# A chain of four small layers on one core: K of the graph attentions spread by VectorE, a quarter of V by DMA, label sums by halves

## The chip, the core and the metric

The kernel runs on one core of a Trainium2 chip. TensorE (PE) multiplies, VectorE (DVE) and ScalarE (ACT) do the elementwise work, GpSimd (POOL) helps with copies and small powers, SyncE (SP) issues DMA transfers. The metric is the device time of one execution in microseconds (us), lower is better.

## The reference

The input x has 32 sequences of 32 rows and 128 features, float32. Four layers follow each other:

```python
x = L0(x, cond, cond)      # keep half of the channels by score, then a drop mask, rescaled
x = L1(x, cond, ...)       # layer norm + modulation, attention of 16 heads (8 wide), gate; then an MLP (GELU), gate
x = L2(x, cond, mask, ...) # self_feat = [x, q] @ W_self; two graph attentions, A and A transposed; x + relu(sum)
x = L3(x, cond, ...)       # RMS norm + FiLM, attention with one head, projection; then an MLP (GELU)

# one graph attention (L2), 16 heads, keys and values are the first 20 rows:
kv  = self_feat[:, :20]
qh  = (self_feat @ Wq.T + bq).reshape(B, N, H, dh);  kh = (kv @ Wk.T + bk).reshape(B, 20, H, dh)
aff = einsum('bnhd,bmhd->bnhm', qh, kh) / sqrt(dh)
aff = where(A.sum(-1) > 0, aff, NEG) + (A @ w_bias + b_bias)     # "label sums": over 11 labels
out = einsum('bnhf,hgf->bnhg', einsum('bnhm,bmf->bnhf', softmax(aff), kv), Wout) + bout
```

## The kernel before

The rows are cut into four chunks (c = 0 to 3) of 8 sequences or 256 rows, and each chunk goes through the same stages. Each engine has one instruction stream. In which order it takes the stages of the chunks stands in a table written out by hand: `STAGES` lists an engine's stages for one chunk, `TURNS` says by a digit whose chunk's next stage comes, and `s` takes the next of `SHARED`, the work that belongs to no chunk or to all. `turns(engine)` joins the three. Semaphores alone keep the data right.

Attention is numbered a = 0 (layer 1), 1 and 2 (the graph attentions), 3 (layer 3). For a = 0, 1, 2:

- `qkv`: TensorE forms Q and K transposed and V by rows in the two PSUM banks of the chunk (halves `a_lo`, `a_hi`, `b_lo`, `b_hi` of 256 columns). In the kernel before Q goes to `b_lo`, K to `b_hi`, V to `a_lo`.
- ScalarE takes Q out (`qT`, L510) and K (`kx`, L520). In kx, K is spread: four copies for the four heads r of a group of 32 partitions, each times a mask column that is one on the partitions of that head alone. That makes four instructions for each chunk and attention, 128x160 for a = 1, 2 (20 keys of 8 sequences).
- VectorE takes V out (`vS`, L736). From vS it is put into `vb`, block by block along the diagonal, 16 blocks for each chunk (4 by b4, a sequence within 128 rows, times 4 by r). POOL copies them (L442), 32x64 each; for a = 2 the half from b4 = 2 on is moved by SP with DMA (L343, 8 transfers of 8 KB for each chunk).
- `scores`: TensorE multiplies kx with qT (L1025); VectorE adds the edge bias (L760), takes the maximum (L768) and subtracts it (L772); ScalarE takes exp in place (L530); TensorE transposes (L1038), ScalarE takes that out (L534), and `values` multiplies with vb (L1057). vb also holds flag columns, so each product brings the sum of the weights. VectorE divides (L788, L792) into `y`.
- `rel`: TensorE adds self_feat and the two attentions through Wout, folded into V's weights, in PSUM (L1151 to L1158); VectorE adds the positive part to x (L882).

Ahead of the graph attentions `x1t` transposes x, `rowsum` and `self` form self_feat. The MLP of layer 1 (`up0`, `down0`, L1067 and L1082, with GELU on ScalarE, L540) of later chunks is interleaved with the graph attentions of the earlier ones. `edge` sums the labels on TensorE near 16 to 24 us (L1101, for all four chunks at once, three groups of rows one after the other); ScalarE spreads the result later (`edgeb`, L593). POOL also computes the root of each norm (`rstd`, L415) and adds the bias to y (`ysum`, L449). `gates`, `zsel`, `mods`, `films` are gates and modulations.

Of the kernel before, what the change touches and what calls it, by code (L numbers as in the profile page):

```python
# [24 lines left out]
ALU = mybir.AluOpType  # L25
# [4 lines left out]
P = 128  # L30
# [21 lines left out]
BY_POOL = 2  # L52
# [8 lines left out]
def _ordinals(*names):  # L61
# [13 lines left out]
            ("x1t", 0), ("self", 0), *_parts("qkv1", 3), *_parts("qkv2", 3), *_parts("exp1", PAIRS), *_parts("turn1", PAIRS),  # L75
# [4 lines left out]
            ("rowsum", 0), ("v1", 0), ("v2", 0), *_parts("soft1", PAIRS + 2), *_parts("values1", 2),  # L80
# [3 lines left out]
    "pool": [("rstd0", 0), *_parts("v0", 4), ("rstd1", 0), *_parts("v1", 4), *_parts("v2", 2), ("ysum", 0), ("rstd2", 0), ("rstd3", 0)],  # L84
# [3 lines left out]
SHARED = {"pe": [("edge", 0), ("edge", 1), ("edge", 2)],  # L88
# [51 lines left out]
def build(nc, x, cond, condT, adjT, wblk_d, cols, w1, w2, w3, consts, selT_d, rows, brows, out):  # L140
    ctx = ExitStack()
    with ctx:
# [65 lines left out]
        kbias = sb("kbias", [P, 3, R])  # L208
# [20 lines left out]
        kx = [per_chunk("kx0_", [P, CB, R, S]), per_chunk("kx1_", [P, CB, R, NONGT])]  # L229
# [8 lines left out]
        pT = [kx[0][c][:, :, :, :].rearrange("p (i g) r k -> p i (g r k)", i=PAIRS) for c in range(NC)]  # L238
# [60 lines left out]

        def value_block(a, c, b4, r):  # L300
# [10 lines left out]
        def _(sp):  # L311
# [41 lines left out]
        def _(pool):  # L353
# [36 lines left out]
            for a, kb in enumerate((colof("bk1"), colof("bk2", 0), colof("bk2", 1))):  # L390
                pool.tensor_scalar(kbias[:, a, :], rmask, kb, None, ALU.mult)
# [78 lines left out]
        def _(act):  # L470
# [32 lines left out]
            def evac_qkv(a, part, c):  # L503
# [41 lines left out]
            def stage(name, i, c):  # L545
# [58 lines left out]
        def _(dve):  # L604
# [14 lines left out]
            def edge_bias(part):  # L619
# [3 lines left out]
                if part in (0, 2):  # L623
                    dve.wait_ge(edge_mm, 1)
# [622 lines left out]
```

## Time and profile before

| what | value |
|---|---|
| time, median of 3 runs | 151.61 us (151.02 to 152.68) |
| profiled execution, its time | 151.82 us |
| profiled execution, its span | 150.0 us |
| busy share of the span: PE, DVE, ACT, POOL | 89%, 75%, 71%, 45% |
| copies of POOL into vb (L442) | 160 |
| instructions of ScalarE on kx (L520) | 48 |
| transfers vb<-vS by SP | 32 |

The span is the time from the first to the last instruction of the profiled execution; 1.8 us of its time lie around it. Times in the rows are us from the span's start. The granted clock of TensorE is full throughout.

### The profile page before, as it was taken

The page shows a single profiled execution, that of the slowest core. Times are in us where ns is not written, and L with a number is a line of the kernel's source. Part 1 is how long each engine was busy: PE and PEld are TensorE (multiplying, and loading weights), DVE is VectorE, ACT ScalarE, POOL GpSimd, SP SyncE. Part 2 cuts the span into 40 slices and gives each one's busy share as a digit, 9 for nine tenths or more (in the row PEclk, how much of TensorE's full clock was granted, in tenths as well). Part 3 has the DMA queues.
Part 4 walks back from the last instruction along what each step waited for, and adds up shares of the span by engine and source line. Part 5 has one row for each costly group of instructions (what it writes and reads, how often), then busy time and mean ns, then how long its engine had stood idle before and what let it go on. Part 6 is the DMA issues. An engine that isn't in the chain of part 4 may idle for free.

```text
span 150.0 us, 5700 instructions
## 1 busy us (share of the span) xinstructions
PE 133.3 (89%) x2268; PEld 109.0 (73%) x2268; DVE 112.5 (75%) x400; ACT 105.8 (71%) x226; POOL 67.7 (45%) x228
## 2 busy tenths in 40 slices
PE   7999968788789999999899899896799778989992
PEld 4887856576567888898688786774588566767992
DVE  0588699999699797542483799988799999999331
ACT  2994975799795999999999998443472222894540
POOL 3078874277758701116007888888800512030100
DMA  4999977877740000000200111110000000000004
GB/s 140 295 335 280 398 74 36 44 51 43 40 20 0 4 4 0 2 0 5 17 0 7 13 16 13 17 14 6 4 4 7 0 0 4 0 0 0 4 0 140
DMA packets 14572, 7.64 MB, mean 51 GB/s; under 512 B 9873, under 2 KB 13522, under 8 KB 14546
## 3 DMA queue, kind: packets, MB, share of 16 engines
q1 hardware_dynamic: 13810, 6.99, 27.2%
q8 instruction: 18, 0.29, 0.8%
q10 hardware_dynamic: 736, 0.30, 0.7%
q14 instruction: 8, 0.07, 0.1%
HBM read 5.44 MB, written 0.52 MB: 40 GB/s over the span
## 4 chain that ended last, share of the span: by engine, by line
DVE 29%; ACT 18%; POOL 13%; issue 12%; PE 10%; POOLq 0%; DVEq 0%
POOL vb L442 12%; ACT pr L540 4%; PE bank L1082 4%; ACT kx L520 4%; ACT edgeb L593 3%; DVE pr L772 3%; PE bank L1067 2%; DVE p L843 2%; DVE mx L768 2%; DVE xm L727 2%; DVE st L689 2%; DVE y L792 2%; DVE xn L712 2%; DVE xm L731 2%; DVE rs L788 1%
## 5 line engine op out<-in xcount | busy, mean ns | idle before, releaser
L442 POOL COPY vb<-vS 32x64 f32<-32x64 f32 x160 | 39.8, 249 | 26.9 <-issue 17.3
L415 POOL TENSOR_TENSOR rstd<-var,half 128x2 f32<-128x2 f32 x16 | 11.2, 703 | 37.4 <-DVE var L701 25.4
L520 ACT ACTIVATE kx<-bank,kbias,cst 128x160 f32<-128x160 f32 (+1 forms) x48 | 21.1, 534 | 0.0
L534 ACT ACTIVATE kx<-bank 128x512 f32<-128x512 f32 x24 | 13.6, 597 | 7.0 <-PE bank L1038 6.9
L540 ACT ACTIVATE pr<-bank,col 128x256 f32<-128x256 f32 x32 | 13.8, 480 | 6.1 <-PE bank L1067 6.1
L530 ACT ACTIVATE pr<-pr 128x320 f32<-128x320 f32 (+1 forms) x24 | 12.1, 527 | 7.7 <-DVE pr L772 7.6
L1038 PE MATMUL bank<-cst,pr 128*128 128x128 f32 x96 | 14.3, 281 | 0.6 <-ACT pr L530 0.6
L1025 PE MATMUL bank<-kx,qT 32*32 32x80 f32 (+1 forms) x768 | 12.5, 246 | 2.2 <-issue 1.1
L510 ACT ACTIVATE qT<-bank,bqs 128x256 f32<-128x256 f32 x16 | 7.5, 477 | 8.8 <-PE bank L995 8.8
L1025 PEld LDWEIGHTS bank<-kx,qT 32*32 32x32 f32 x768 | 9.4, 103 | 5.2 <-issue 3.0
L1057 PE MATMUL bank<-vb,kx 128*32 128x36 f32 x768 | 11.1, 201 | 1.4 <-ACT kx L534 0.6
L1038 PEld LDWEIGHTS bank<-cst,pr 128*128 128x128 f32 x96 | 10.4, 141 | 2.4 <-ACT pr L530 1.0
L1057 PEld LDWEIGHTS bank<-vb,kx 128*32 128x32 f32 x768 | 8.8, 111 | 4.4 <-issue 2.9
L916 PE MATMUL bank<-cst,xn 128*128 128x128 f32 x32 | 6.5, 286 | 4.8 <-DVE xn L712 2.0
L760 DVE TENSOR_TENSOR pr<-bank,edgeb 128x320 f32<-128x320 f32 x16 | 7.2, 484 | 3.8 <-PE bank L1025 3.7
L1082 PE MATMUL bank<-w1s,pr 128*128 128x128 f32 x64 | 9.1, 278 | 0.3 <-ACT pr L540 0.3
L923 PE MATMUL bank<-spin 128*128 128x256 f32 x28 | 8.5, 451 | 1.0 <-POOL spin L363 1.0
L916 PEld LDWEIGHTS bank<-cst,xn 128*128 128x128 f32 x32 | 3.8, 141 | 7.1 <-DVE xn L709 2.7
L1067 PE MATMUL bank<-xm,w3s 128*128 128x256 f32 x32 | 8.5, 389 | 0.3 <-DVE xm L731 0.2
L1067 PE MATMUL bank<-xm,w1s 128*128 128x256 f32 x32 | 8.8, 386 | 0.0
L1082 PEld LDWEIGHTS bank<-w1s,pr 128*128 128x128 f32 x64 | 8.2, 191 | 0.8 <-ACT pr L540 0.5
L1082 PE MATMUL bank<-w3s,pr 128*128 128x128 f32 x64 | 8.3, 275 | 0.0
(186 smaller groups left out, 325.3 us busy)
## 6 DMA issues: line engine op xcount, KB each, us to landing
pr<-in_adjT SPq DMA_DIRECT2D x2, 512.0 KB, 6.6
gates<-gaten SPq DMA_DIRECT2D x32, 32.0 KB, 4.1
w1s<-in_w SPq DMA_DIRECT2D x1, 768.0 KB, 10.2
w3s<-in_w SPq DMA_DIRECT2D x1, 640.0 KB, 11.7
vb<-vS SPq DMA_DIRECT2D x32, 8.0 KB, 2.3
out<-xres SPq DMA_DIRECT2D x4, 128.0 KB, 1.9
w2s<-in_w SPq DMA_DIRECT2D x1, 448.0 KB, 12.6
w1s<-in_w SPq DMA_DIRECT2D x1, 384.0 KB, 4.8
```

What stands on the lines that cost most here:

```text
L415: pool.tensor_tensor(rstd[c][:, :], var[c][:, :], half[:, :], ALU.pow).then_inc(pool_did[c], 1)
L442: pool.tensor_copy(*value_block(int(name[-1]), c, i, r)).then_inc(vb_pool[c], 1)
L520: last = act.activation(kx[i][c][:, :, r, 0:kn], b_hi[c][:, 0:CB * kn].rearrange("p (b k) -> p b k", k=kn), ACT.Identity, bias=kbias[:, a, ...
L530: act.activation(v, v, ACT.Exp).then_inc(exp_done[c], 1)
L534: act.activation(pT[c][:, i, :], bank[c][i][:, :], ACT.Copy).then_inc(pt_in[c], 1)
L540: act.activation(hid[c][:, i, :], quarter[(i + 2) % 4][c], ACT.Gelu, bias=colof(name, i)).then_inc(gelu_done[c], 1)
L916: last = pe.transpose(dst[:, P * t:P * t + P], src(t), ident)
L1025: last = pe.matmul(bank[c][j // 2][slot:slot + S, R * kn * g:R * kn * (g + 1)], qT[i][c][rows4, S * b:S * b + S], kx[i][c][rows4, b, :, 0: ...
L1038: last = pe.transpose(bank[c][i][:, P * g:P * g + P], w[c][:, i, g, :, :].rearrange("p r k -> p (r k)"), ident)
L1057: last = pe.matmul(bank[c][h][S * b4:S * b4 + S, at:at + VW], pT[c][:, h, P * group + slot:P * group + slot + S], vb[buf(a)][c][:, b4, t, ...
L1067: last = pe.matmul(quarter[(i + 2) % 4][c], w("w1", i), xm[c][:, :], start=True, stop=True)
L1082: last = pe.matmul(b_lo[c][:, P * t:P * t + P], hid[c][:, i, P * t:P * t + P], w("w2", i), start=False, stop=((i, t) == (MLP - 1, T - 1)))
```

## The change

- K of the graph attentions (a = 1, 2) is spread by VectorE in one instruction, `(K + bk) * mask`, 128x640 from PSUM (new stages `k1`, `k2`, function `expand_keys`), in place of four on ScalarE. For a = 0 ScalarE goes on as before. The layout of kx has r ahead of the sequence now. The biases of a = 1, 2 need no table of their own (`kbias` is smaller).
- For a = 1, 2 Q goes to `a_lo` and V to `b_lo`. K and V of a = 2 wait until those of a = 1 are taken out, Q of a = 2 only for Q of a = 1.
- For a = 1 the last quarter of V (b4 = 3) is moved by SP: four transfers for each chunk. SP takes the chunks in the order `SPREAD`.
- The label sums are formed by halves: chunks 0 and 1 first (all three groups), then chunks 2 and 3, each with a signal of its own; the turn of chunk 3 in PSUM is guarded accordingly.
- `TURNS` is new for all four engines, from the start on.

```diff
-BY_POOL = 2
+BY_POOL = {1: 3, 2: 2}
...
-            ("x1t", 0), ("self", 0), *_parts("qkv1", 3), *_parts("qkv2", 3), *_parts("exp1", PAIRS), *_parts("turn1", PAIRS),
+            ("x1t", 0), ("self", 0), ("qkv1", 0), ("qkv2", 0), *_parts("exp1", PAIRS), *_parts("turn1", PAIRS),
...
-            ("rowsum", 0), ("v1", 0), ("v2", 0), *_parts("soft1", PAIRS + 2), *_parts("values1", 2),
+            ("rowsum", 0), ("k1", 0), ("v1", 0), ("k2", 0), ("v2", 0), *_parts("soft1", PAIRS + 2), *_parts("values1", 2),
...
-SHARED = {"pe": [("edge", 0), ("edge", 1), ("edge", 2)],
+SPREAD = ((1, 0), (1, 1), (2, 0), (2, 1), (1, 2), (1, 3), (2, 2), (2, 3))
+
+SHARED = {"pe": _parts("edge", 2),
...
-    "pool": "ss02ss3s10 0011022112 203s333s12 300011ss00 1220221320 3331013322 113203123",
+    "pool": "sss02s3s10 0s10011212 s223033s31 23010110s0 0333022321 0313122212 03123",
...
-            for c in CH:
-                sp.wait_ge(v_in[c], 3)
-                for b4 in range(BY_POOL, BT):
+            for a, c in SPREAD:
+                sp.wait_ge(v_in[c], a + 1)
+                if a == 2:
+                    sp.wait_ge(vb_dma[c], 16 * R * (BT - BY_POOL[1]))
+                for b4 in range(BY_POOL[a], BT):
                     for r in range(R):
-                        sp.dma_start(*value_block(2, c, b4, r)).then_inc(vb_dma[c], 16)
+                        sp.dma_start(*value_block(a, c, b4, r)).then_inc(vb_dma[c], 16)
...
-                    act.wait_ge(qkv_mm[c], 3 * a + 2)
-                    act.activation(qT[i][c][:, :], b_lo[c], ACT.Identity,
+                    act.wait_ge(qkv_mm[c], 3 * a + (1 if a in (1, 2) else 2))
+                    act.activation(qT[i][c][:, :], a_lo[c] if a in (1, 2) else b_lo[c], ACT.Identity,
...
+            def expand_keys(a, c):
+
+                dve.wait_ge(qkv_mm[c], 3 * a + 3)
+                dve.wait_ge(ld_const, 16)
+                dve.scalar_tensor_tensor(
+                    out=keys(a, c).rearrange("p r b k -> p r (b k)"),
+                    in0=b_hi[c][:, 0:CB * NONGT].unsqueeze(1).to_broadcast([P, R, CB * NONGT]),
+                    scalar=colof("bk2", a - 1), in1=rmask.unsqueeze(2).to_broadcast([P, R, CB * NONGT]),
+                    op0=ALU.add, op1=ALU.mult).then_inc(k_in[c], 1)
...
                         if a == 2:
-                            pe.wait_ge(k_in[c], a)
+                            pe.wait_ge(q_in[c], a)
...
                 elif part == 1:
+                    if a == 2:
+                        pe.wait_ge(k_in[c], a)
+                        pe.wait_ge(v_in[c], a)
...
-                            kx[i][c][rows4, b, :, 0:kn], start=True, stop=True)
+                            keys(a, c)[rows4, :, b, :], start=True, stop=True)
...
-                    pe.wait_ge(adj_float, i + 1)
-                    for cc in CH:
-                        even = S * (1 - cc % 2)
+                    for g, rows in enumerate(GROUPS):
+                        if i == 0:
+                            pe.wait_ge(adj_float, g + 1)
+                        for k in range(2):
+                            cc, even = 2 * i + k, S * (1 - k)
```

What the new tables do shows at three places. In the names the last digit is the chunk; `kx0_`, `vS0_`, `vb0_` belong to graph attention 1 and `kx1_`, `vS1_`, `vb1_` to graph attention 2.

VectorE from the last turn of layer 1's MLP input on, where V of chunks 0 and 1 is taken out. Before:

```order
L731 TENSOR_TENSOR xm3<-xm3,mods 128x256
L809 TENSOR_TENSOR xres1<-xm1,xres1 128x256
L736 COPY vS0_0<-bank0_0 128x256
L736 COPY vS1_0<-bank0_0 128x256
L877 SCALAR_TENSOR_TENSOR zsel1<-bank1_1,selTb 96x256
L803 TENSOR_TENSOR xm2<-bank2_1,gates 128x256
L809 TENSOR_TENSOR xres2<-xm2,xres2 128x256
L760 TENSOR_TENSOR pr20<-bank0_0,edgeb0 128x16x20
```

And now:

```order
L739 TENSOR_TENSOR xm3<-xm3,mods 128x256
L897 SCALAR_TENSOR_TENSOR zsel1<-bank1_1,selTb 96x256
L751 SCALAR_TENSOR_TENSOR kx0_0<-bank0_1,col,cst 128x640
L744 COPY vS0_0<-bank0_1 128x256
L751 SCALAR_TENSOR_TENSOR kx1_0<-bank0_1,col,cst 128x640
L751 SCALAR_TENSOR_TENSOR kx0_1<-bank1_1,col,cst 128x640
L744 COPY vS0_1<-bank1_1 128x256
L744 COPY vS1_0<-bank0_1 128x256
L751 SCALAR_TENSOR_TENSOR kx1_1<-bank1_1,col,cst 128x640
L821 TENSOR_TENSOR xm2<-bank2_1,gates 128x256
L827 TENSOR_TENSOR xres2<-xm2,xres2 128x256
L778 TENSOR_TENSOR pr20<-bank0_0,edgeb0 128x16x20
```

K and V of chunk 1 stand in front of the first edge bias of chunk 0 (`pr20`), where V of chunk 1 stood behind its softmax; four K spreads are in this stretch, and the other four follow between the first `y` of chunk 0 and its `rel`.

POOL, the copies into vb from the first V of graph attention 1 to the bias add of chunk 0. Before:

```order
L442 COPY vb0_0<-vS0_0 32x8x8 x12
L442 COPY vb0_1<-vS0_1 32x8x8 x8
L420 COPY vb1_2<-band 128x32x4
L420 COPY vb1_3<-band 128x32x4
L442 COPY vb0_0<-vS0_0 32x8x8 x4
L442 COPY vb1_0<-vS1_0 32x8x8 x4
L442 COPY vb0_1<-vS0_1 32x8x8 x4
L442 COPY vb0_2<-vS0_2 32x8x8 x8
```

And now:

```order
L450 COPY vb0_0<-vS0_0 32x8x8 x4
L450 COPY vb0_1<-vS0_1 32x8x8 x4
L450 COPY vb0_0<-vS0_0 32x8x8 x4
L450 COPY vb0_1<-vS0_1 32x8x8 x8
L450 COPY vb0_0<-vS0_0 32x8x8 x4
L428 COPY vb1_3<-band 128x32x4
L450 COPY vb1_0<-vS1_0 32x8x8 x8
L450 COPY vb0_3<-vS0_3 32x8x8 x12
L457 TENSOR_TENSOR y0_0<-y0_0,bout 128x256
L450 COPY vb0_2<-vS0_2 32x8x8 x8
```

V of chunks 0 and 1 is copied in turns, V of chunk 3 is done ahead of the bias add of chunk 0, and V of chunk 2 behind it.

SP, the transfers from vS to vb. Before:

```order
L335 DMA gates<-gaten 32x1x256 x32
L343 DMA vb1_0<-vS1_0 32x8x8 x8
L343 DMA vb1_1<-vS1_1 32x8x8 x8
L343 DMA vb1_2<-vS1_2 32x8x8 x8
L343 DMA vb1_3<-vS1_3 32x8x8 x8
```

And now:

```order
L342 DMA gates<-gaten 32x1x256 x32
L352 DMA vb0_0<-vS0_0 32x8x8 x4
L352 DMA vb0_1<-vS0_1 32x8x8 x4
L352 DMA vb1_0<-vS1_0 32x8x8 x8
L352 DMA vb1_1<-vS1_1 32x8x8 x8
L352 DMA vb0_2<-vS0_2 32x8x8 x4
L352 DMA vb0_3<-vS0_3 32x8x8 x4
L352 DMA vb1_2<-vS1_2 32x8x8 x8
L352 DMA vb1_3<-vS1_3 32x8x8 x8
```

The four transfers of chunk 2 for graph attention 1 stand behind 24 others, each waiting in line for what is in front.

## Rows read from the trace of the kernel before

**Rows 1.** The chain that ended last, shares of the span by line (page).

```profile
POOL vb L442 12%; ACT pr L540 4%; PE bank L1082 4%; ACT kx L520 4%; ACT edgeb L593 3%; DVE pr L772 3%; PE bank L1067 2%; DVE p L843 2%; DVE mx L768 2%; DVE xm L727 2%; DVE st L689 2%; DVE y L792 2%; DVE xn L712 2%; DVE xm L731 2%; DVE rs L788 1%
```

**Rows 2.** Busy time by stage, all engines.

```profile
core 0: us, PE busy (x) PEld busy (x) DVE busy (x) ACT busy (x) POOL busy (x), PEclk, DMA share, GB/s
...
57.70:66.40 8.70, 8.44 (x59) 7.48 (x58) 5.06 (x18) 8.53 (x23) 1.11 (x2) 1.00 0.00 1
66.40:82.90 16.50, 15.90 (x224) 13.59 (x223) 7.30 (x19) 16.03 (x41) 6.42 (x28) 1.00 0.09 7
82.90:97.90 15.00, 14.04 (x443) 11.11 (x443) 13.51 (x39) 12.25 (x31) 12.31 (x46) 1.00 0.18 14
97.90:137.60 39.70, 34.09 (x731) 27.14 (x724) 36.59 (x157) 19.14 (x39) 14.13 (x37) 1.00 0.03 4
```

**Rows 3.** POOL in order of time: start, us, instructions, idle before.

```profile
66.99 3.41 POOL L442 COPY vb<-vS 32x64 f32<-32x64 f32 x12 [4.74 <-issue]
78.36 2.25 POOL L442 COPY vb<-vS 32x64 f32<-32x64 f32 x8 [7.96 <-issue]
...
81.38 13.95 POOL L442 COPY vb<-vS 32x64 f32<-32x64 f32 x44
```

**Rows 4.** ScalarE in order of time, one K of graph attention 1.

```profile
63.74 1.63 ACT L520 ACTIVATE kx<-bank,kbias,cst 128x160 f32<-128x160 f32 x4
65.22 0.89 ACT L540 ACTIVATE pr<-bank,col 128x256 f32<-128x256 f32 x2
```

**Rows 5.** VectorE in order of time.

```profile
33.64 1.28 DVE L772 TENSOR_TENSOR pr<-bank,mx 128x512 f32<-128x512 f32 x2
34.84 1.28 DVE L768 TENSOR_REDUCE mx<-bank 128x16 f32<-128x512 f32 x2
...
39.26 0.43 DVE L736 COPY vS<-bank 128x256 f32<-128x256 f32 x1 [1.34 <-PE bank L1003]
...
84.13 0.25 DVE L788 RECIPROCAL rs<-bank 128x16 f32<-128x16 f32 x1
...
87.78 0.89 DVE L760 TENSOR_TENSOR pr<-bank,edgeb 128x320 f32<-128x320 f32 x2
88.59 0.87 DVE L768 TENSOR_REDUCE mx<-pr 128x16 f32<-128x320 f32 x2
...
97.86 0.43 DVE L882 SCALAR_TENSOR_TENSOR xres<-bank,xres 128x256 f32<-128x256 f32 x1 [0.23 <-PE bank L1158]
```

**Rows 6.** SP's issues from vS to vb: durations (ns) and landing.

```profile
L343 SPq DMA_DIRECT2D vb<-vS x32: 585/612/1722, 68.6 to 99.2; - x32
...
DMA to landing us min/median/max: 1.8/2.3/3.3
...
80.57 1.24 SPq L343 DMA_DIRECT2D vb<-vS  x2
```

**Rows 7.** TensorE in order of time.

```profile
78.71 0.61 PE L1003 MATMUL bank<-w2s,xm 128*128 128x128 f32 x4
79.16 0.59 PE L1138 MATMUL bank<-xm,ones 128*96 128x256 f32 x2
79.59 0.59 PE L1142 MATMUL bank<-xm,w2s 128*128 128x256 f32 x2
...
80.52 0.43 PE L995 MATMUL bank<-xm,w2s 128*128 128x160 f32 x2
80.79 0.27 PE L1146 MATMUL bank<-zsel,qselfb 96*128 96x256 bf16 x1
...
82.89 0.47 PE L1057 MATMUL bank<-vb,kx 128*32 128x36 f32 x32
...
117.08 0.86 PE L1057 MATMUL bank<-vb,kx 128*32 128x36 f32 x64 [0.34 <-ACT kx L534]
```

**Rows 8.** A copy of POOL in the chain, and VectorE at that time.

```profile
93.05 0.53 POOL vb L442
...
93.00 0.48 DVE L772 TENSOR_TENSOR pr<-pr,mx 128x320 f32<-128x320 f32 x1
```

More of the change, by code:

```diff
@@ L207, in build @@
         ones96 = sb("ones96", [P, PARTS * B])
-        kbias = sb("kbias", [P, 3, R])
+        kbias = sb("kbias", [P, R])
         half = sb("half", [P, T])
@@ L236, in build @@
         mx = per_chunk("mx", [P, PAIRS, G * R])
-        pT = [kx[0][c][:, :, :, :].rearrange("p (i g) r k -> p i (g r k)", i=PAIRS) for c in range(NC)]
+        pT = [kx[0][c][:, :].rearrange("p (i w) -> p i w", i=PAIRS) for c in range(NC)]
         rs = per_chunk("rs", [P, 2, T * 2 * R])
@@ L298, in buf, with keys @@
             return 0 if a in (0, 1) else 1
+        def keys(a, c):
+            kn = keys_of(a)
+            return kx[buf(a)][c][:, 0:R * CB * kn].rearrange("p (r b k) -> p r b k", r=R, k=kn)
         def value_block(a, c, b4, r):
@@ L389, in _ @@
             pool.wait_ge(ld_const, 16)
-            for a, kb in enumerate((colof("bk1"), colof("bk2", 0), colof("bk2", 1))):
-                pool.tensor_scalar(kbias[:, a, :], rmask, kb, None, ALU.mult)
+            pool.tensor_scalar(kbias[:, :], rmask, colof("bk1"), None, ALU.mult)
             pool.tensor_scalar(bqs[:, 0:1], colof("bq1"), 1.0 / DH, None, ALU.mult)
@@ L519, in evac_qkv @@
                 for r in (2 * part - 2, 2 * part - 1):
-                    last = act.activation(kx[i][c][:, :, r, 0:kn],
+                    last = act.activation(keys(a, c)[:, r, :, :],
                                           b_hi[c][:, 0:CB * kn].rearrange("p (b k) -> p b k", k=kn),
-                                          ACT.Identity, bias=kbias[:, a, r:r + 1], scale=rmask[:, r:r + 1])
+                                          ACT.Identity, bias=kbias[:, r:r + 1], scale=rmask[:, r:r + 1])
                 if part == 2:
@@ L623, in edge_bias @@
                 if part in (0, 2):
-                    dve.wait_ge(edge_mm, 1)
+                    dve.wait_ge(edge_mm, half + 1)
                     at[half]["noedge"] = step(
@@ L1046, in values @@
                     pe.wait_ge(zeroed, 1 if a == 0 else 1 + NC)
-                    pe.wait_ge(vb_pool[c], R * (BT * (a + 1) if a < 2 else 2 * BT + BY_POOL))
-                    if a == 2:
-                        pe.wait_ge(vb_dma[c], 16 * R * (BT - BY_POOL))
+                    pe.wait_ge(vb_pool[c], R * (BT + sum(BY_POOL[k] for k in range(1, a + 1))))
+                    if a > 0:
+                        pe.wait_ge(vb_dma[c], 16 * R * sum(BT - BY_POOL[k] for k in range(1, a + 1)))
                 pe.wait_ge(pt_in[c], PAIRS * a + h + 1)
@@ L1094, in stage @@
                 elif name == "edge":
[L1095 removed]
                     if i == 0:
                         pe.wait_ge(ld_wblk, 16)
[L1098 to L1106 removed]
+                    for g, rows in enumerate(GROUPS):
[3 more added lines that the diff above has]
+                            cc, even = 2 * i + k, S * (1 - k)
+                            last = pe.matmul(edge_sum[i], wblk[0:rows, g, even:even + P],
+                                             adjf[g][0:rows, CW * cc:CW * cc + CW],
+                                             start=(g == 0 and k == 0), stop=(g == len(GROUPS) - 1 and k == 1))
+                    last.then_inc(edge_mm, 1)
                 elif name in ("turn_x0", "turn_x1", "turn_x2", "turn_x3"):
```

46 lines of the change are left out of this document (21 added, 25 removed).

## The prediction

> **What bounds the kernel now.** I read the chain that ended last first, then the stages, then the queue that the chain names. The chain [rows 1] gives POOL's copies into vb (L442) 12% of the span, the largest share of any line, and ScalarE's kx (L520) 4%. By stage [rows 2] the picture splits. From 57.7 to 82.9 us ScalarE is busy for 24.56 of 25.2 us, TensorE for 24.34, VectorE for only 12.36. From 82.9 to 97.9 VectorE has 13.51 of 15.0 and TensorE 14.04. From 97.9 to 137.6 VectorE has 36.59 of 39.7 and sets the time. POOL [rows 3] copies for chunk 0 from 66.99, stands for 7.96 us because the V of chunk 1 isn't there, and from 78.36 runs with hardly a gap: 44 copies in 13.95 us, then more. So three things lie within a microsecond or two of each other in the middle: ScalarE's work (it delivers x and K late), POOL's copies, and behind both TensorE, which has hardly any free time. A change that frees the first two finds the third at once.
>
> **What the change takes away.** ScalarE loses 32 instructions of 128x160 (eight K, four each). They follow each other at 0.37 us (63.74 to 65.22 is four) [rows 4], so 32 x 0.37 = 11.8 us. POOL loses 16 copies: twelve of them took 3.41 us, 44 took 13.95, so 0.28 to 0.32 each [rows 3], 4.6 to 5.1 us in all. Two tiny kbias instructions near 10 us go too, and nothing waits for them.
>
> **What it adds to VectorE.** Eight scalar_tensor_tensor of 128x640 from PSUM, a form that the trace doesn't have. 128x512 from PSUM step at 0.60 us (33.64 to 34.84 is two), 128x320 at 0.40 (87.78 to 88.59 is two) [rows 5]. It can't be below the first nor, I think, above two of the second: 0.60 to 0.80, and the slope between the two rows gives 0.73. So 5.8 us (4.8 to 6.4). Four of the eight stand in front of the softmax of chunks 0 and 1, where VectorE has some 13 us free [rows 2]; they cost nothing as long as that cover is there. The other four stand between the first `y` of chunk 0 and the add of `rel` of chunk 0, where it isn't.
>
> The Trainium skill (VectorE: DVE Perf Modes, The TRN2 errata) prices an instruction with a PSUM source at 120 cycles plus one for each element at 0.96 GHz. That would be an estimate of 0.79 us for 640 elements, and the forecast below would be 0.2 us later for the four that count.
>
> **What it adds to SP.** 16 transfers more, 48 in place of 32, and in an order of its own: four for each of chunks 0 and 1, then eight and eight for graph attention 2, and only then chunks 2 and 3. An issue takes 0.61 us at the median, 0.59 to 1.72. Eight go out ahead of 80.57; the 24 from there to the last one at 99.2 make 23 steps in 18.6 us, so 0.81 each. A transfer lands 2.3 us after its issue [rows 6]. With the first V ready at about 67, chunk 2's four are issued after 24 others: 67 + 28 x 0.81 + 2.3 = 92.0, chunk 3's by 95.2, the last of all by 67 + 48 x 0.81 + 2.3 = 108.2. TensorE takes up the products for chunks 2 and 3 right behind `rel` of chunk 0, at about 95 and 98 by the sum below, and the last one, now at 117.08 [rows 7], near 115: in time, but by three microseconds only for the first two.
>
> **What moves.** K lies in kx by the head first now, so TensorE reads a score's right side in four runs of 20 or 32 columns instead of one. The K product reads xm in such runs already, 160 columns in 0.27 us (80.52 to 80.79 [rows 7]), in step with 0.43 for 256 in one run: I cost it at nothing. The label sums by halves and the new order at the start leave VectorE's work up to the first gate as it was, and VectorE is the busy engine there. Chunk 0 comes earlier, other chunks later. I take 0 for this part, between a gain of 1.5 us (VectorE's stall of 1.34 us ahead of 39.26 [rows 5] and small ones) and a loss of 1. In the middle, chunk 1's x1 is turned ahead of part of the MLP of chunks 2 and 3, so that V of chunk 1 comes right behind V of chunk 0, some 10 us before its old place: POOL's stall of 7.96 us is filled. Before the first product with vb of chunk 0 TensorE now has less to do: V of chunk 2 (0.45), the two products of rowsum of chunk 3 (0.43 each) and K of chunk 2 (0.27) come behind it [rows 7], 1.6 us.
>
> **The sum**, against the profiled execution (151.82 us, of which 150.0 are span; the median of the runs is 151.61):
> - First product with vb of graph attention 1, chunk 0: at 82.89 now [rows 7]. Minus 1.6 us of work in front, minus the 0.86 us that TensorE stands idle between 57.7 and 82.9 [rows 2]: 80.4. ScalarE can't be late there, it has 11.8 us less. The first `y` follows 0.6 us later: 81.0 (now 84.13, since VectorE had other work in front of it).
> - From there to the add of `rel` of chunk 0 VectorE takes 13.73 us now (84.13 to 97.86 [rows 5]). It gets four K (2.92) and a V copy (0.34) and loses a maximum and two subtractions of 128x320 (1.20): +2.06. Idle time of 1.2 us in it is used up. So 14.6 us, and the add is at 95.6 in place of 97.86.
> - The rest, 97.86 to 150.0, has the same instructions in nearly the same order and VectorE bounds most of it: unchanged.
> - Total: -2.3 us. 147.7 us of span, 149.5 for such an execution, and **149.3 us** against the median.
>
> **Rivals.**
> - *TensorE runs solid to `rel`.* If VectorE keeps up, TensorE's order alone decides; in the three stages from 57.7 to 97.9 it stands idle 1.8 us by its busy time, and more by its steps, since a matmul's modelled end reaches over small gaps. Counting steps I get about 5 us of free time. `rel` would be at 92.9 and the time 146.6. For it: ScalarE's 11.8 us are large. Against it: VectorE's 14.6 us between `y` and `rel`. Chance 0.2.
> - *The gain is eaten.* VectorE's K spread stands in a fixed queue: K of graph attention 2 of chunk 0 waits for the V product of the same pass and holds back K and V of chunk 1. If POOL also stays in step with the chain (it has 28 copies and the bias add, some 9 to 10 us, between V of chunk 3 at about 85 and the product for chunk 2 at about 95), the middle ends where it ended. 151.6, chance 0.2.
> - *SP's queue becomes the chain, and it is slower.* The last transfer lands at 67 + 48p + 2.3, with p the pitch of an issue. It is late for graph attention 2 of chunk 3, whose product stands at 117.08 now, from p = 1.0 us. Each 0.1 us more costs 4.8 us: at 1.1 the time is 156.4. For it: 48 issues in a row, half of them of a form with waits, and single issues of up to 1.72 us [rows 6]. Against it: the median of 0.61 and 0.81 on the mean. Chance 0.1.
> - *VectorE holds up POOL.* A copy of POOL steps at 0.28 us in a quiet stretch, but the one at 93.05 takes 0.53, and it starts while VectorE subtracts a maximum from SBUF to SBUF (93.00, 0.48) [rows 8]. If each K spread stopped POOL for its own 0.73 us, the four behind `y` would put 2.9 us on POOL's 9 to 10, and `rel` and all behind it would come 2.3 us later than in the sum: no gain, 151.6. I count it in the second rival. The Trainium skill (SBUF — State Buffer, SBUF: two separate sides) has such a rule: VectorE with two SBUF inputs and POOL lock one port pair, and the loser is blocked for the whole instruction. K comes from PSUM and only the mask from SBUF, so by that rule these eight don't block; the stretched copy agrees with it, as the subtraction has both inputs in SBUF.
>
> **How the numbers follow.** Chances: the forecast (148 to 150.5) 0.5, the better case 0.2, no change 0.2, slower 0.1. The range leaves out half of the better case's far end and the slow rival: 146.0 to 152.0. It takes in the unknowns: the K spread at 0.60 or 0.80 (-0.5, +0.3), the start (-1.5, +1). About 1% is what a measurement of this kernel can tell from no change, 1.5 us: faster by more than that (under 150.1) 0.64, within it 0.25, slower 0.11.
>
> **What would show it.** In the changed kernel's profile: K spread of 0.6 to 0.8 us a step on VectorE; ScalarE with idle time between 60 and 90; POOL's stall at 70 gone, but a new one of some us ahead of V of chunk 3, near 80; the first product with vb of chunk 0 at 80 to 81; VectorE without idle time from there to `rel` at 95 to 96; SP's issues at under 1 us, the last one near 107; from `rel` to the end 52 us. Wrong would be the forecast if `rel` came before 93.5 or after 97, if the start moved by over 1 us, or if the stretch behind `rel`, which I took as given, grew: there the last V of chunks 2 and 3 comes by SP's queue just in time.

## The result, and the profile after

The changed kernel takes **150.28 us** (median of 6, 149.71 to 151.55); the kernel before took 152.69 us in the same comparison (6, 151.02 to 154.0). The ratio is **0.9895, 95% interval 0.9855 to 0.9934**. (The ratio leaves out disturbed runs; the two medians alone are 2.4 us apart.) The forecast was 149.3 us, and by its own -2.3 us a ratio of 0.985: right in sign, and just outside the interval, the ratio's gain of 1.05% being two thirds of it. Three later comparisons of the same two kernels gave 0.9836 (0.9798 to 0.9874), 0.9862 (0.9807 to 0.9917) and 0.984 (0.9789 to 0.989). Over all executions the medians are 150.11 us (24) against 152.43 us (65), 2.3 us apart.

The profiled execution took 149.71 us with a span of 147.9, against 151.82 and 150.0. The chain of the changed kernel by engine and by line (page), which answers to [rows 1]:

```profile
PE 41%; DVE 25%; ACT 11%; issue 4%; DVEq 0%
PE bank L1091 8%; PE bank L1106 8%; PE bank L1062 4%; PE bank L1081 4%; PE bank L1049 3%; PE bank L1015 2%; ACT kx L528 2%; ACT pr L538 2%; PE bank L936 2%; DVE xm L735 2%; PE bank L1027 2%; DVE xm L739 2%; DVE st L697 2%; DVE p L861 2%; DVE pr L778 2%
```

POOL's 12% are gone and ScalarE's kx shrank; TensorE leads with 41% of the span. Busy time in three stages, cut at the first product with vb of chunk 0 and at `rel` of chunk 0 (compare [rows 2]):

```profile
core 0: us, PE busy (x) PEld busy (x) DVE busy (x) ACT busy (x) POOL busy (x), PEclk, DMA share, GB/s
57.70:80.10 22.40, 22.27 (x263) 18.66 (x261) 15.91 (x41) 13.51 (x33) 9.00 (x32) 1.00 0.09 7
80.10:96.50 16.40, 15.35 (x450) 12.89 (x450) 14.96 (x39) 11.11 (x25) 9.89 (x35) 1.00 0.19 15
96.50:147.90 51.40, 44.08 (x800) 35.24 (x798) 41.24 (x172) 22.85 (x48) 12.51 (x29) 1.00 0.08 15
```

TensorE is busy for 22.27 of 22.4 us and then for 15.35 of 16.4: 1.2 us of idle time in 38.8. Before it had 1.8 us in 40.2 [rows 2].

The first gate (VectorE's product with `gates` for chunk 0), before and after:

```profile
42.63 0.42 DVE L803 TENSOR_TENSOR xm<-bank,gates 128x256 f32<-128x256 f32 x1
```

```profile
42.00 0.42 DVE L821 TENSOR_TENSOR xm<-bank,gates 128x256 f32<-128x256 f32 x1
```

VectorE in order of time, answering to [rows 5]: the K spreads (L751), V copies (L744), the first `y` (81.55) and `rel` (L902).

```profile
66.26 0.88 DVE L751 SCALAR_TENSOR_TENSOR kx<-bank,col,cst 128x640 f32<-128x640 f32 x1 [2.14 <-PE bank L1027]
69.04 1.68 DVE L751 SCALAR_TENSOR_TENSOR kx<-bank,col,cst 128x640 f32<-128x640 f32 x2 [1.57 <-PE bank L1027]
70.64 0.75 DVE L744 COPY vS<-bank 128x256 f32<-128x256 f32 x2
72.19 0.88 DVE L751 SCALAR_TENSOR_TENSOR kx<-bank,col,cst 128x640 f32<-128x640 f32 x1 [0.81 <-PE bank L1027]
...
81.55 0.24 DVE L806 RECIPROCAL rs<-bank 128x16 f32<-128x16 f32 x1
...
83.06 0.89 DVE L751 SCALAR_TENSOR_TENSOR kx<-bank,col,cst 128x640 f32<-128x640 f32 x1
...
90.96 0.87 DVE L751 SCALAR_TENSOR_TENSOR kx<-bank,col,cst 128x640 f32<-128x640 f32 x1
...
96.50 0.42 DVE L902 SCALAR_TENSOR_TENSOR xres<-bank,xres 128x256 f32<-128x256 f32 x1
```

Two K spreads step from 69.04 to 70.64: 0.80 us each, and not the 0.73 of the sum. An estimate by the Trainium skill's formula (VectorE: DVE Perf Modes, The TRN2 errata), 120 cycles plus one for each of the 640 elements at 0.96 GHz, is 0.79 us; the trace agrees.

TensorE in order of time ([rows 7]): the first product with vb, the waits up to `rel`'s last product (95.76), and two stops behind it.

```profile
80.10 0.47 PE L1081 MATMUL bank<-vb,kx 128*32 128x36 f32 x32
...
90.56 1.09 PE L1062 MATMUL bank<-cst,pr 128*128 128x128 f32 x8 [0.50 <-ACT pr L538]
...
95.76 0.70 PE L1181 MATMUL bank<-y,cst 128*128 128x256 f32 x2 [0.55 <-DVE y L810]
...
99.81 0.22 PE L1049 MATMUL bank<-kx,qT 32*32 32x80 f32 x1 [1.27 <-issue]
...
103.85 0.36 PE L1049 MATMUL bank<-kx,qT 32*32 32x80 f32 x13 [0.90 <-issue]
```

POOL ([rows 3]) and SP ([rows 6]):

```profile
67.59 1.10 POOL L450 COPY vb<-vS 32x64 f32<-32x64 f32 x4 [8.03 <-issue]
71.17 6.54 POOL L450 COPY vb<-vS 32x64 f32<-32x64 f32 x20 [2.48 <-issue]
...
85.54 3.89 POOL L450 COPY vb<-vS 32x64 f32<-32x64 f32 x12 [4.53 <-issue]
```

```profile
L352 SPq DMA_DIRECT2D vb<-vS x48: 585/611/1460, 67.6 to 104.2; - x48
...
DMA to landing us min/median/max: 1.8/1.9/3.1
```

POOL's stall of 7.96 us ahead of V of chunk 1 [rows 3] is down to 2.48, and a new one of 4.53 stands ahead of V of chunk 3. SP's 48 issues make 47 steps in 36.6 us, 0.78 each, and none of these transfers is waited for.

### The profile page after: what moved, and what is told of

Same layout as the page of the kernel before. It is cut to its first block, busy times and chain, and to the rows that moved or that the text cites. A ratio compares the mean times of both kernels' runs of the same rounds, so it can differ in the third digit from the quotient of the medians.

```text
span 147.9 us, 5686 instructions
## 1 busy us (share of the span) xinstructions
PE 133.6 (90%) x2268; PEld 107.9 (73%) x2268; DVE 119.2 (81%) x408; ACT 94.6 (64%) x194; POOL 64.8 (44%) x210
## 4 chain that ended last, share of the span: by engine, by line
PE 41%; DVE 25%; ACT 11%; issue 4%; DVEq 0%
PE bank L1091 8%; PE bank L1106 8%; PE bank L1062 4%; PE bank L1081 4%; PE bank L1049 3%; PE bank L1015 2%; ACT kx L528 2%; ACT pr L538 2%; PE bank L936 2%; DVE xm L735 2%; PE bank L1027 2%; DVE xm L739 2%; DVE st L697 2%; DVE p L861 2%; DVE pr L778 2%
## 5 line engine op out<-in xcount | busy, mean ns | idle before, releaser
L450 POOL COPY vb<-vS 32x64 f32<-32x64 f32 x144 | 37.0, 257 | 25.9 <-issue 17.6
L1049 PE MATMUL bank<-kx,qT 32*32 32x80 f32 (+1 forms) x768 | 13.0, 247 | 2.6 <-issue 2.2
L751 DVE SCALAR_TENSOR_TENSOR kx<-bank,col,cst 128x640 f32<-128x640 f32 x8 | 7.0, 881 | 4.5 <-PE bank L1027 4.5
L1091 PE MATMUL bank<-xm,w1s 128*128 128x256 f32 x32 | 9.4, 389 | 0.0
L1106 PE MATMUL bank<-w1s,pr 128*128 128x128 f32 x64 | 8.4, 278 | 0.1
L1106 PEld LDWEIGHTS bank<-w3s,pr 128*128 128x128 f32 x64 | 7.9, 192 | 0.4
L528 ACT ACTIVATE kx<-bank,kbias,cst 128x256 f32<-128x256 f32 x16 | 8.0, 576 | 0.0
```

What stands on the lines that cost most here:

```text
L450: pool.tensor_copy(*value_block(int(name[-1]), c, i, r)).then_inc(vb_pool[c], 1)
L528: last = act.activation(keys(a, c)[:, r, :, :], b_hi[c][:, 0:CB * kn].rearrange("p (b k) -> p b k", k=kn), ACT.Identity, bias=kbias[:, r:r ...
L1049: last = pe.matmul(bank[c][j // 2][slot:slot + S, R * kn * g:R * kn * (g + 1)], qT[i][c][rows4, S * b:S * b + S], keys(a, c)[rows4, :, b, ...
L1091: last = pe.matmul(quarter[(i + 2) % 4][c], w("w1", i), xm[c][:, :], start=True, stop=True)
L1106: last = pe.matmul(b_lo[c][:, P * t:P * t + P], hid[c][:, i, P * t:P * t + P], w("w2", i), start=False, stop=((i, t) == (MLP - 1, T - 1)))
```

## The experiments

Each was timed beside the kernel before; "rel" is the VectorE add of chunk 0. I use 150.1 us for the changed kernel. Where a TensorE row is shown, the bracket behind it gives the idle time before it and what ended it.

**K by ScalarE again**, for all chunks and for chunks 2 and 3 alone. A helper `spread(a, c)` chooses the old way, with the old PSUM halves and their waits, so that more than the K instructions goes back to what it was:

```diff
+                    if a in (1, 2) and not spread(a, c):
+                        evac_qkv(a, 1, c)
+                        evac_qkv(a, 2, c)
                     return
...
             def expand_keys(a, c):
+                if not spread(a, c):
+                    return
```

> The new orders stay, but K of the graph attentions is spread by ScalarE again: after each Q four instructions of 128x160, and Q, K and V in the PSUM halves of before. ScalarE gets 32 x 0.37 = 11.8 us more, VectorE 8 x 0.80 = 6.4 us less. Theory of the prediction (ScalarE's late K held the middle): ScalarE has 2.54, 1.63 and 3.38 us idle between 62 and 75 us, in which six groups of four (8.9 us) don't fit; the first product with vb of chunk 0 goes from 80.1 back to 82 or later, VectorE gives back at most 3.2 us behind it, and the time is 0.5 to 1.5 us above the changed kernel. Rival (VectorE between the first y and rel is what counts, and the order brought the gain): the time is 1 to 2.5 us below the changed kernel.

> Only chunks 2 and 3 have their K spread by ScalarE again (16 instructions, 5.9 us), chunks 0 and 1 stay with VectorE. By the sum of the prediction the four spreads behind the first y stand on VectorE's path with 0.80 each: rel of chunk 0 would come at 93.5 to 95 in place of 96.50, and the time falls by 1.5 to 3 us. Rival: TensorE's order sets rel anyway, or K of chunks 2 and 3 is now late from ScalarE; rel within 0.7 us of 96.5 and the time within 0.7 us of the changed kernel.

All on ScalarE: **158.29 us** (ratio 1.0378, 1.0339 to 1.0416). Chunks 2 and 3 alone: **155.44 us** (1.0209, 1.0163 to 1.0256). TensorE's waits, all on ScalarE:

```profile
67.22 1.10 PE L1023 MATMUL bank<-xm,w2s 128*128 128x256 f32 x4 [1.71 <-ACT kx L535]
...
71.66 0.67 PE L1023 MATMUL bank<-xm,w2s 128*128 128x256 f32 x2 [1.48 <-ACT kx L535]
...
92.91 0.93 PE L1059 MATMUL bank<-kx,qT 32*32 32x80 f32 x64 [2.87 <-ACT kx L535]
...
99.29 0.88 PE L1072 MATMUL bank<-cst,pr 128*128 128x128 f32 x6 [1.55 <-ACT pr L545]
```

and for chunks 2 and 3 alone:

```profile
90.03 0.91 PE L1059 MATMUL bank<-kx,qT 32*32 32x80 f32 x64 [2.87 <-ACT kx L535]
...
95.72 1.10 PE L1072 MATMUL bank<-cst,pr 128*128 128x128 f32 x8 [1.12 <-ACT pr L545]
```

The mechanism stood (the first product with vb went to 82.81 in the first one), the price did not: eight us in place of at most 1.5. All six of its executions have a mean clock of 0.966 to 0.989, so a part of the eight is the clock. The second expectation failed outright. VectorE had 3.2 us less to do, and `rel` still came at 101.23. TensorE waited for K and then for the exponentials that queue behind K on ScalarE. The first two waits, for Q of graph attention 2, come from the old halves, which must be free of K first; what K's instructions would cost without them wasn't run. ScalarE was not full: in the second kernel it was busy for 15.55 of the 19.84 us between the first `y` and `rel`. So its free time was there, but not at the place where K stands in its queue.

**All of V of graph attention 1 by POOL** (`BY_POOL = {1: 4, 2: 2}`, the fourth quarter right behind the third, no transfers for a = 1).

> The last quarter of V of graph attention 1 is copied by POOL again (16 copies, 4.6 us, right behind the third quarter), and SP has 32 transfers. Theory: the copies for chunks 0 and 1 fall into POOL's idle time of 4.53 us ahead of 85.54 and cost nothing, those of chunks 3 and 2 push the bias add of chunk 0 from 89.5 to 90.7 and the end of V of chunk 2 by 2.3 us, close to where TensorE wants it: 0 to 1 us slower than the changed kernel. Rival (a quarter of V by SP was needed for the gain): V of chunk 0 is late as well, the first product with vb is at 82 or later, and the time is 1.5 us or more above.

**151.04 us** (0.9901, 0.9868 to 0.9935), 0.9 us above the changed kernel. Its first product with vb:

```profile
81.14 0.47 PE L1082 MATMUL bank<-vb,kx 128*32 128x36 f32 x32 [0.96 <-POOL vb L428]
```

The size is the theory's, the place is the rival's: V of chunk 0 was late by 1 us, since its copies stand in turns with chunk 1's.

**Work and order taken apart.** Old work in the new tables (K by ScalarE, all V by POOL, label sums whole), new work in the old tables (each K spread right in front of the V copy of its pass), and only the label sums undone. Undone means: all four chunks at once, at the later of the two places, where chunks 2 and 3 stood. This is the edit for the label sums:

```diff
                     if i == 0:
-                        pe.wait_ge(ld_wblk, 16)
+                        return
+                    pe.wait_ge(ld_wblk, 16)
...
-                        for k in range(2):
+                        for cc in CH:
...
-                    last.then_inc(edge_mm, 1)
+                    last.then_inc(edge_mm, 2)
```

> The new orders with the work as before: K by ScalarE, all of graph attention 1's V by POOL, label sums for all chunks at once (where the sums of chunks 2 and 3 stood). The new order alone. With K by ScalarE in the new order the time was 158.3 us, with all V by POOL 151.0 against 150.1. If the costs add up: 159 us. If POOL's copies hide behind the late ScalarE, as they should where ScalarE is the one that is waited for: 158 us, as without them. Rival: the new order is good by itself and only the place of K in ScalarE's queue was bad; then under 155, which these numbers already speak against.

> The order tables of before with the new work: K by VectorE right in front of each V copy, a quarter of V by SP, label sums by halves. The new work alone. By the mechanism of the prediction ScalarE's 11.8 us come free at once, but V of chunk 1 stays behind the softmax of chunk 0, so POOL's stall stays; the four K spreads of chunks 1 to 3 fall into VectorE's busy stretch. I expect 150.5 to 152.5 us, most of the gain gone. Rival (the work brings the gain, the order little): 150 us, as the changed kernel.

> Only the label sums are undone: TensorE forms them for all four chunks at once, at the place in its order where chunks 2 and 3 stood. With K by ScalarE, V by POOL and whole sums the first gate was at 49.4 us, with K by ScalarE alone at 41.3. Theory: the sums by halves are what lets VectorE form the bias of chunks 0 and 1 early, and the new start order needs that: first gate at 48 to 50 us, the time 7 to 9 us above the changed kernel. Rival (POOL's longer queue or the mix was the cause): under 2 us. The prediction had counted this part at nothing, between -1.5 and +1.

Old work, new order: **167.36 us** (1.0969, 1.0911 to 1.1027). New work, old order: **157.35 us** (1.0323, 1.0264 to 1.0383). Label sums whole: **158.32 us** (1.0395, 1.0348 to 1.0441). The first is off my number by 8 us, which is about the label sums' price, as the third shows: over the changed kernel, K by ScalarE costs 8.2 us, V by POOL 0.9, the whole label sums 8.2, and all three together 17.3. In the third TensorE stands still early and the first gate is at 50.33 us in place of 42.00:

```profile
21.36 0.69 PE L936 MATMUL bank<-cst,xn 128*128 128x128 f32 x2 [3.70 <-DVE xn L717]
...
23.13 6.86 PE L1126 MATMUL bank<-pr,wblk 128*128 128x256 f32 x24
32.62 1.04 PE L1015 MATMUL bank<-xm,w1s 128*128 128x256 f32 x2 [2.63 <-DVE xm L739]
```

```profile
30.02 0.43 DVE L634 TENSOR_SCALAR noedge<-bank 64x256 f32<-64x256 f32 x1 [7.70 <-PE bank L1126]
```

VectorE waits 7.70 us for the sums with its later work queued behind (in the changed kernel this instruction starts at 22.40 without a wait). Part of this price is the clock. While TensorE stood idle for 3.70 us the granted clock fell to the lower of its two levels (1.2 GHz, 0.50 in the rows), and it was partly there again later; in the changed kernel it is full there:

```profile
20.00:24.00 4.00, 2.64 (x8) 2.00 (x9) 2.09 (x11) 0.99 (x1) 2.97 (x5) 0.50 0.60 54
32.00:36.00 4.00, 3.38 (x12) 2.92 (x13) 2.95 (x11) 1.45 (x4) 0.74 (x1) 0.61 0.84 37
```

The 24 label sums took 6.86 us here, where 12 take 2.86 in the changed kernel, and the products from 32.62 to 36.36 took 3.7, where the same ones take about 2.1. So, as an estimate from these rows, up to 2.7 of the 8.3 us at the gate are the clock. All six executions of this kernel have a mean clock of 0.946 to 0.967, and those of the old work in the new order 0.938 to 0.958. Whole sums at the earlier of the two places were not run, so the price is that of sums that are whole and late.

The second kernel was expected to lose most of the gain; it is 5 us slower than the kernel before. In it K of graph attention 2 waits for two VectorE instructions, which the old table places behind other work:

```profile
67.89 0.51 PE L1026 MATMUL bank<-xm,w2s 128*128 128x160 f32 x2 [0.85 <-DVE vS L748]
...
79.44 0.51 PE L1026 MATMUL bank<-xm,w2s 128*128 128x160 f32 x2 [1.93 <-DVE vS L748]
...
93.82 0.68 PE L1026 MATMUL bank<-xm,w2s 128*128 128x160 f32 x2 [1.11 <-DVE vS L748]
```

**K spreads done twice**, those of chunks 0 and 1, and those of chunks 2 and 3:

```diff
+                if c < 2:        # the other kernel: c > 1
+                    chain(spread())
                 spread().then_inc(k_in[c], 1)
```

> Each of the four K spreads of chunks 0 and 1 is done twice (the second waits for the first and writes the same), 0.80 us and a wait each, 3.2 to 3.8 us of VectorE more at 66 to 73 us. VectorE stands idle for 4.5 us there. By the prediction they cost nothing: within 0.5 us of the changed kernel. Rival (TensorE waits for each K, because K of graph attention 2 needs K of attention 1 taken out): 1.5 to 3 us more, first product with vb at 81.5 or later.

> Each of the four K spreads of chunks 2 and 3, behind the first y of chunk 0, is done twice: 3.2 to 3.8 us of VectorE more where it has no idle time. By the sum of the prediction all of it comes on the path: rel of chunk 0 at 99.7 to 100.3 and 153.3 to 154 us. Rival (TensorE sets this stretch as well, VectorE's work only fills gaps): rel within 1.5 us of 96.5, time within 1.5 us.

Early: **153.9 us** (1.0095, 1.0059 to 1.0132). Late: **153.92 us** (1.0084, 1.0048 to 1.0121). The late ones behave as the sum says: `rel` at 99.91, 19.02 us behind the first `y` where it was 14.95. The early ones refute the cover. TensorE, early ones twice:

```profile
68.58 0.51 PE L1024 MATMUL bank<-xm,w2s 128*128 128x160 f32 x2 [0.74 <-DVE vS L744]
...
74.00 0.51 PE L1024 MATMUL bank<-xm,w2s 128*128 128x160 f32 x2 [1.71 <-DVE vS L744]
...
77.69 0.44 PE L940 MATMUL bank<-cst,xres 128*128 128x128 f32 x2 [0.82 <-DVE xres L831]
...
83.87 0.47 PE L1085 MATMUL bank<-vb,kx 128*32 128x36 f32 x32
```

VectorE's idle time there lies between rounds, TensorE to VectorE and back, and each round has hardly any slack: 3.6 us more of VectorE brought the first product 3.8 us later (83.87 in place of 80.10).

**K spreads made shorter**: only the first head's 160 columns, for chunks 2 and 3 (run twice), then for all. The rest of kx is not K (zeros from POOL for graph attention 2, what stood there before for graph attention 1), so the output is another one.

```diff
+                if c > 1:        # for all of them: c >= 0
...
+                        out=keys(a, c)[:, 0, :, :].rearrange("p b k -> p (b k)"),
+                        in0=b_hi[c][:, 0:CB * NONGT], scalar=colof("bk2", a - 1),
+                        in1=rmask[:, 0:1].to_broadcast([P, CB * NONGT]),
```

> The four K spreads of chunks 2 and 3 write only the columns of the first head of each group, 128x160 in place of 128x640; the rest of kx keeps what it held, so the output of these chunks is another one. POOL fills two buffers with zeros in its idle time ahead of 67 us. VectorE has 4 x 0.45 to 0.50 = 1.8 to 2.0 us less between the first y and rel of chunk 0. If VectorE alone bounds that stretch, rel comes 1.8 us or more earlier, 94.7 or before. My theory now is that TensorE stands right behind: in the changed kernel it is idle for only 0.49 and 0.44 to 0.55 us between 57.7 us and rel, and the work ahead of rel is the same as before the change. Then rel comes at 95.4 to 95.9, and the time falls by 0.5 to 1.1 us.

> The four late K spreads at 128x160 once more (output differs as before). In executions at full clock: if TensorE bounds the stretch, rel at 96.0 to 96.3 and 149.2 to 149.6 us; if VectorE does and the first execution was an accident, rel at 94.7 and 148 us.

> All eight K spreads write only the first head's columns, 128x160, zeros elsewhere: 4 us less of VectorE than in the changed kernel, half of it in front of the softmax of chunks 0 and 1 (the output is another one). If TensorE's own order bounds everything from 57.7 us on, the first product with vb stays at 79.9 to 80.2 and rel at 96.0 to 96.3: as with the four late ones alone. If the early spreads were a delay (doubling them had cost 3.8 us), the first product comes 0.5 to 2 us earlier.

Late ones: 151.09 us (0.9891, 0.9829 to 0.9952, four of its six executions with the clock below full, see the end) and **149.87 us** (0.9845, 0.9804 to 0.9887). All: **149.64 us** (0.9823, 0.977 to 0.9875). `rel` came at 96.10 and 96.01 for the late ones, just behind the 95.4 to 95.9 that I first expected, and at 95.70 for all, with the first product with vb at 79.69, between the two cases named. VectorE of the second, where a spread takes 0.38 and now waits for TensorE:

```profile
81.47 0.24 DVE L818 RECIPROCAL rs<-bank 128x16 f32<-128x16 f32 x1
...
84.13 0.38 DVE L757 SCALAR_TENSOR_TENSOR kx<-bank,col,cst 128x160 f32<-128x160 f32 x1 [0.43 <-PE bank L1039]
...
85.28 0.38 DVE L757 SCALAR_TENSOR_TENSOR kx<-bank,col,cst 128x160 f32<-128x160 f32 x1 [0.43 <-PE bank L1039]
...
96.01 0.42 DVE L914 SCALAR_TENSOR_TENSOR xres<-bank,xres 128x256 f32<-128x256 f32 x1
```

First `y` to `rel` is 14.54 us in place of 14.95: 2 us less of VectorE brought 0.4. With all eight short, 4 us less, it is 14.56, and from 58.83 (x of chunk 0 taken out) to the first product 20.86 in place of 21.09. Between first `y` and `rel`, then, adding to VectorE costs in full and taking from it brings a fifth of what is taken: TensorE stands right behind it.

**A try at a faster version**: three of the late V copies by ScalarE, behind its Q. The edge bias of chunk 3, another work of ScalarE, moves behind the weights of chunk 1.

```diff
+                    for k in ((2, 3) if (a, c) == (1, 3) else (2,) if (a, c) == (2, 2) else ()):
+                        act.wait_ge(k_in[k], a + 1)
+                        act.activation(vS[buf(a)][k][:, :, :].rearrange("p t d -> p (t d)"), b_lo[k], ACT.Copy)\
+                            .then_inc(v_in[k], 1)
```

> A try at a faster version: three of the four V copies of chunks 2 and 3 behind the first y go from VectorE (0.34 us each in step) to ScalarE, each behind the K spread of its pass, and the edge bias of chunk 3 is spread by ScalarE after the weights of chunk 1 instead of in between. VectorE has 1.0 us less between y and rel, ScalarE 1.1 us more where it stands idle for about 4.9 us in 20. With TensorE right behind, at most 0.9 us can be had: 0.3 to 0.9 us faster. Rival: ScalarE brings the weights of chunk 1 later (they left it at 86.8 and 89.6) and TensorE waits for them: up to 1.5 us slower.

**152.95 us** (1.0033, 0.999 to 1.0076): the rival, and more. TensorE waited 1.25 us for a V copy and 1.58 for the exponentials, ahead of which the edge bias now stands. Since two things moved, this run doesn't say what each cost. Of the kernels tried that compute everything, none is faster than the changed one.

**The changed kernel again**, three times, since the ratios scatter around the forecast's.

> The changed kernel as it is, to get its ratio to the kernel before more exactly. The two profiled executions differ by 2.1 us in 151.8 (ratio 0.986), the first twelve times by 0.9895 (0.9855 to 0.9934). If the mechanism of the prediction holds with its size, the ratio is 0.984 to 0.987. The rival is that half of it came from one execution: 0.989 to 0.993.

> The changed kernel as it is, once more, because the two ratios so far (0.9895 and 0.9836) lie on either side of the forecast's. If the sum was right (span 147.7 against 150.0) the ratio comes out at 0.984 to 0.987 again; if the gain is half of it, at 0.989 to 0.993.

> The changed kernel again. At full clock I expect a mean of 149.6 to 150.0 against 152.0 to 152.4 of the kernel before, the 2.3 us of the sum; with a granted clock of 0.977 to 0.989 in a third to a half of its executions, each of them 0.8 to 1.5 us longer, against a quarter of before's. If the clock has nothing to do with it, the executions below full clock are as long as the others.

Medians 150.11, 149.84 and 149.84 us; the ratios stand above. `rel` came at 96.29, 96.57 and 96.75, and from there to the end 51.4, 51.9 and 51.9 us. By the granted clock, mean of an execution: at 0.998 or more the changed kernel takes 149.74 us on the mean (14 executions) against 152.19 (45), ratio 0.984; below it 150.68 (10 of 24) against 153.19 (14 of the 59 whose clock is known).

## Why the prediction was right or wrong

The total came out near the forecast, but not by its terms. **The step that failed is the reading of the middle**: that VectorE alone bounds the way from the first `y` to `rel` of chunk 0 (14.6 us, with a K spread at 0.73), and that its idle time ahead of it is cover. The whole -2.3 us was to come between the first gate and `rel`. By the rows that stretch went from 55.23 us (42.63 to 97.86) to 54.50 (42.00 to 96.50), 0.7 us less; in the three other traces of the changed kernel it is 54.48 to 54.59. The start brought another 0.6 us and the part behind `rel` 0.7, two places where the forecast had nothing. (These two scatter: the gate comes at 41.70 to 42.26 in those three traces. The kernel before has one trace only, so how steady its 55.23 is stays open.)

What was missed in the middle is TensorE. The 1.6 us of its work that the sum takes from in front of the first product with vb still stand in front of `rel`. Before the change TensorE needed 14.97 us from that product to `rel` (82.89 to 97.86), 0.9 of them idle:

```profile
85.11 0.67 PE L993 MATMUL bank<-xm,w2s 128*128 128x256 f32 x2 [0.33 <-issue]
...
90.99 0.51 PE L1025 MATMUL bank<-kx,qT 32*32 32x80 f32 x32 [0.20 <-ACT kx L520]
...
96.28 0.67 PE L1151 MATMUL bank<-y,cst 128*128 128x256 f32 x2 [0.38 <-POOL y L449]
```

Without the idle time and with the 1.6 us that is 15.65, so from 80.4 even a TensorE that never waits reaches `rel` at 96.05, an estimate from these rows and 0.45 after the forecast. It came at 96.50, with 1.05 us of idle time.

- **Starting point.** 151.61 us was the median of three; 65 executions of the kernel before give 152.43. Taken from there, the same -2.3 us is 150.1, and the changed kernel's 24 give 150.11. The first comparison showed 1.05%, the four together 1.42% on the mean (ratios 0.9895, 0.9836, 0.9862, 0.984). So 0.8 us of the miss of 1.0 us in the time is the base; the rest is inside the scatter. That the first ratio was too small for the sum was scatter too: with the clock full on both sides the difference is 2.45 us, near the sum's 2.3. Below full clock, in 10 of 24 executions against 14 of 59, either kernel is 0.9 to 1.0 us longer; whether the changed one loses the clock more often is not settled by these counts.
- **First product with vb, forecast 80.4**: 80.10. TensorE's 0.86 us of idle time went, as the sum said. Adding up TensorE's idle entries from 8 us to `rel` gives 7.1 us before, 5.6 after and 5.4 in `same_again`, with nearly the same work in front (60 and 62 transposes of weights, the same 32 V products and so on). That difference of 1.5 us is the 1.4 by which `rel` comes earlier; about half of it lies ahead of 57.7 us.
- **First `y`, forecast 81.0**: 81.55, so 1.45 us behind the product and not 0.6, the largest single miss of a term. A `zsel` in front of it on VectorE waited 0.88 us for TensorE.
- **First `y` to `rel`, forecast 14.6**: 14.95. The term that was mis-sized is the K spread, 0.80 and not 0.73, four times 0.07. Its mechanism was half wrong: I had VectorE as the one bound. It is idle for only 0.34 us, but TensorE for only 1.05. With the K spreads 2 us shorter the stretch shrank by 0.4, not by 2.
- **The early K spreads "cost nothing as long as that cover is there": this step failed.** The 13 us (12.8 of 25.2 by [rows 2]) of free time of VectorE were no cover. At their real size they cost little, some 0.2 us by `all_one_head`, which is inside the scatter; so at that size the number held. But the reason given for it was wrong: VectorE was still idle for 6.5 us of 22.4 there, and 3.6 us more cost 3.8.
- **`rel`, forecast 95.6**: 96.50, 0.9 late. **Behind it, forecast unchanged**: 51.4 in place of 52.1, and 51.4 to 51.9 in the others. TensorE's idle time behind `rel` is 4.2 us where it was 5.5; why is open. The errors cancel, so the span of 147.9 beside the forecast 147.7 is luck in good part.
- **"0 for this part" for start and order: the number held, the reasoning did not.** The first gate moved from 42.63 to 42.00, inside the range given. But undoing the label sums alone costs 8.2 us, the old work in the new order 17, the new work in the old order 7. Inside the new order the prices of the parts add up (8.2, 0.9 and 8.2 to 17.3); what they don't add up to is the change, which brings 2.3. In these runs the order and the work are each worth something only with the other.
- **ScalarE's 11.8 us "can't be late there"** held, and was worth more than I gave it: with K on ScalarE and the old halves the first product is 2.7 us later and the end 8 us.
- **Rivals.** TensorE did run nearly solid to `rel`, but my "about 5 us of free time" came from counting steps; it was the 1.8 us by busy time, so 92.9 was out of reach. The last rival, POOL held up by VectorE's K spreads, is settled by the copies themselves. Between 67 and 97 us each copy that ran beside a K spread and nothing else of VectorE took 0.23 us, and so did most others; the long ones (0.37 to 0.56) lie beside a subtraction or an addition with both inputs in SBUF:

```profile
L450 POOL COPY vb<-vS x3: 228/229/231, 72.3 to 72.9; 32x64 f32<-32x64 f32 x3
...
L450 POOL COPY vb<-vS x1: 508/508/508, 92.6 to 92.6; 32x64 f32<-32x64 f32 x1
...
92.57 0.48 DVE L790 TENSOR_TENSOR pr<-pr,mx 128x320 f32<-128x320 f32 x1
```

The first line lies in the K spread from 72.19 to 73.07, the second beside the subtraction in the third. The Trainium skill (SBUF — State Buffer, SBUF: two separate sides) lets a VectorE instruction with two SBUF inputs lock the port pair that it shares with POOL; K comes from PSUM, and the trace agrees in both cases. As to SP as the chain, its pitch was 0.78, forecast 0.81.

## What to carry to other kernels

Idle time of an engine is cover only if nobody waits for the instruction you put into it; in a round between two engines the slack is that of the round, so look at who waits for the result. When work is moved from in front of a mark to behind it, it leaves the first stretch and enters the next: add it there, on its own engine. Where two engines are within a few tenths of each other, adding to the one that leads costs its full price and relieving it brings almost nothing: price both signs apart. A hand-made order and the work it carries are one thing; undoing a part that was costed at nothing cost 8 us here, so a part's price in one order says nothing of what it brings over the old order.

## What the runs showed of the hardware

TensorE's granted clock fell in some executions. In that of `k_late_one_head` it had been full, with TensorE busy for 38.48 of 39.3 us, and then was 0.74 on the mean for 13 us, so partly at the lower of its two levels (1.2 GHz):

```profile
57.70:97.00 39.30, 38.48 (x760) 32.26 (x762) 30.30 (x82) 24.93 (x58) 19.93 (x69) 1.00 0.13 10
97.00:110.00 13.00, 10.97 (x374) 8.15 (x370) 9.50 (x33) 5.41 (x13) 6.90 (x20) 0.74 0.16 13
```

Others with the same stretch kept it. In `labels_whole` it fell early, around the label sums and behind idle time of TensorE (see there), to 0.965 over the execution.

The stops that end on "issue" inside a group of TensorE's matmuls (1.27 us at 99.81, 0.90 at 103.85 above) come at the same places with other lengths in other executions of the same program: 0.96 and 0.90, 1.46 and 1.17, 1.24 and 1.17. The kernel before has one too, 1.12 us at 106.60. What they wait for the profile doesn't show. These two stops alone scatter the span by about 0.8 us among four executions, which is a third of the gain that was to be predicted.
